# GpSimd's scatters of the sorted tokens' rows: two per scan step in steps 0 to 27 in place of one per step in steps 0 to 55

## The chip, the cores and the metric

The kernel runs on one NeuronCore of a Trainium2 chip. The metric is the device time of one execution in microseconds (us). The engines that the text names are PE (TensorE, matmuls), DVE (VectorE), ACT (ScalarE), POOL (GpSimd), and SP, the engine whose queue issues most of the plain DMAs. Each runs its own list of instructions in order; they meet only at semaphores.

## The reference, cut to what matters

The input x is 8 sequences of 512 tokens of 128 values. After a layer norm it goes through two branches, whose product is added to x:

```python
xn = _layernorm(x, axis=-1)
s = _L0_attn_ref(xn, ...)      # a state-space layer
g = _silu(_L0_ffn_ref(xn, ...))  # a mixture of experts
return x + s * g

# in the state-space layer: 512 steps, one after another
def step(state, bc):
    b_t, c_t = bc
    s = state @ A_bar + b_t
    s = _layernorm(s, ln_st_g, ln_st_b)
    return (s, c_t * s)

# in the mixture: every token goes to 2 of 8 experts
topw, topi = jax.lax.top_k(logits, 2)
h = gelu(einsum('bsd,edh->ebsh', xn, ew1) + eb1)
eo = einsum('ebsh,ehd->ebsd', h, ew2) + eb2
moe_out = einsum('bsd,bse->bsd', eo, w_dense)
for i in range(3):
    moe_out = moe_out @ expm(gens[i])
```

## The kernel before

**The scan.** Every sequence is cut in 16 segments of 32 steps, so that 128 segments run side by side, one on each partition. The segments' starting states are found by repetition: 5 rounds, the first of 20 steps, the others of 32. Together these are 148 scan steps, t = 0 to 147 (`STEPS`), and everything else of the main part is hung on this counter. Each of the five engines has its own loop over t, in which it does its share of the step and then what else is listed for that t. A step is a DVE transpose of the state (L949), 8 small PE products (L1047, semaphore `product`), a reciprocal root and a multiply-add on DVE (L961). DVE's next step waits for PE's `product`; PE's waits for DVE's transpose. At the end of a round (t = 19, 51, 83, 115) there is a boundary with two more products (L1052, L1053).

**The experts.** Each token has two copies, one per expert that it goes to. The front part works out for each copy a row in a table sorted by expert, `sorted_rows` in device memory, one table for each half of the tokens. GpSimd writes the rows there: a `scatter(i)` (L1682) is an indirect DMA that puts 128 rows of 129 values in their places. There are 64, numbers 0 to 31 for the first half and 32 to 63 for the second. `SCATTER_LEAD` = 8 are issued before the scan, and then number 8 + t in step t, after a wait for that step's `product`, for t = 0 to 55.

From step 26 on (`FIRST_SLOT`) the sorted rows are worked on in 78 tiles of 128 rows, in "slots": 4 of every 5 steps (`SLOT_AT`). In the slot of tile j, PE transposes the rows of tile j (L1463, which waits for the DMA of the rows), does the first layer of tile j-2 (L1470) and the second of tile j-3 (L1480); ACT evacuates each (L1589, L1597) and copies the outcome of tile j-3 to one of five buffers, `rows_out` (L1604). One step later GpSimd sends these rows back with an indirect DMA, `rows_back` (L1699, to `token_rows`). ACT's copy of tile g waits until the DMA of tile g-5 has left the buffer (L1603).

Every third slot GpSimd also works out row numbers (`row_numbers`, L1692). The fifth step of each group holds other work of PE: a product for the abel branch (L1435) and for C (L1455) in steps 30, 45, 60, 75, 90, the gate (L1442) in steps 35, 50, 65, and transposes (L1450) in steps 40, 55, 70. So 15 steps make a full turn.

**The biases eb2.** A second small work of GpSimd lies in steps 20, 21 and 22: `eb2_split` (L402) splits the rotated second bias into three bf16 parts, one per step, each after the step's scatter. ACT has the input ready in step 19 (L1620).

**SP's list.** SP runs in order, and around the first slot its list is:

```python
sp.wait_ge(sem("eb2_parts"), 5)                    # L298, GpSimd's splits
sp.dma_start(eb2_parts, ...)                       # L299
sp.wait_ge(sem("eb2_stored"), 16)                  # L301
sp.dma_start(experts[0:3, ...], eb2_parts ...)     # L302
...
sp.wait_ge(sem("eb2_stored"), 32)                  # L1774
for g in range(RECORDS): fetch(g)                  # 5 records of an expert's weights, L1743
for c in range(3): load_rows(c)                    # sorted rows, L1749
```

A record holds all of an expert's weights, the parts of eb2 among them, so no record is fetched before those have arrived. `load_rows(0)` waits for all 32 scatters of the first half (L1752); the second half's scatters are first asked for at the table's 40th tile and, by DVE, at the start of the last round (L953, t = 116).

Of the kernel before, what the change touches and what calls it, by code (L numbers as in the profile page):

```python
# [39 lines left out]
def build(nc, I, out):  # L40
    NB, T, H = I["L0_attn_x"].shape
    S = I["L0_attn_A"].shape[0]
    E, _, F = I["L0_ffn_ew1"].shape
    NROT = I["L0_ffn_gens"].shape[0]
    K = F // P
# [5 lines left out]
    Q = NS // HALVES  # L51
# [10 lines left out]
    with ExitStack() as ctx:  # L62
        sems = {}

        def sem(name):
            if name not in sems:
                sems[name] = ctx.enter_context(nc.semaphore(name))
            return sems[name]
# [333 lines left out]
        def eb2_split(pool, j):  # L402

            x = eb2r[:, :] if j == 0 else eb2_rest[:, j - 1]
            pool.wait_ge(sem("eb2_copied"), 1)
            if j:
                pool.wait_ge(sem("eb2_parts"), 2 * j)
            pool.tensor_copy(eb2_part[:, j, 0:W], x).then_inc(sem("eb2_parts"), 1)
            if j < 2:
                pool.wait_ge(sem("eb2_parts"), 2 * j + 1)  # L410
                pool.tensor_tensor(eb2_rest[:, j], x, eb2_part[:, j, 0:W], ALU.subtract).then_inc(sem("eb2_parts"), 1)
# [490 lines left out]
        def roots_before(r):  # L902

            return PER0 + (r - 1) * L if r else 1
# [225 lines left out]
        def fallback(eng, one_round, redo):  # L1130

            eng.wait_ge(sem("agreed"), 1)
            settled = eng.value_load(agreed[0:1, 0:1], min_val=0, max_val=1)
            with eng.If(settled < 1):
                if one_round is not None:
                    with eng.Fori(0, SEG) as r:
                        one_round(eng, r)
                redo(eng)
            eng.end_ifs()
# [9 lines left out]
        def round_of(t):  # L1149
            r, k = divmod(t + FIRST_STEP, L)  # L1150
            return r, k, t + 1 + r
# [20 lines left out]
        SCATTER_LEAD = 8  # L1172
# [13 lines left out]
        def value_steps(n):  # L1186
            if n >= SUMMED:
                return MIX_AT[n] + 5, MIX_AT[n] + 8
            return MIX_AT[n] + 5, MIX_AT[n] + 5 + (3 * SUB + VALUES_PER_STEP[n] - 1) // VALUES_PER_STEP[n]
# [3 lines left out]
        def scaled_part(act, n, part):  # L1193
            _, _, _, a, rest_g = factors(n)
            j = 3 * (n - SUMMED) + part
            if part == 0:
                act.wait_ge(sem("factor"), 5 * n + 5)
            if j >= 2:
                m, p = divmod(j - 2, 3)
                if p == 2:  # L1200
                    act.wait_ge(sem("ffn"), SUMMED + m + 1)
                else:
                    act.wait_ge(sem("summed"), 2 * m + p + 1)
            for s in range(SUB):
                row = pulls[:, n % 4, s, part, 0:P] if part < 2 else abel[:, n, s, :]
                scale = a[:, s, part:part + 1] if part < 2 else rest_g[:, s:s + 1]
                t = act.activation(scaled_rows[j % 2][:, s, :], row, ACT.Copy, scale=scale)  # L1207
            t.then_inc(sem("scaled"), 1)

        def summed_part(pool, n, part):  # L1210
            v = values[n % 4]
            j = 3 * (n - SUMMED) + part
            pool.wait_ge(sem("scaled"), j + 1)
            if part:
                pool.wait_ge(sem("summed"), 2 * (n - SUMMED) + part)
            else:
                pool.wait_ge(sem("mix_rows"), n + 1)
            pool.tensor_tensor(v, v, scaled_rows[j % 2], ALU.add).then_inc(sem("ffn" if part == 2 else "summed"), 1)  # L1218
# [95 lines left out]
        def normalise(eng, again, n):  # L1314
            r = Rho[:, n * SUB + 1:(n + 1) * SUB + 1]
            eng.tensor_tensor(state_rows(n), state_rows(n), r.unsqueeze(2).broadcast_to([P, SUB, S]), ALU.mult).then_inc(sem("normalised"), 1)
# [44 lines left out]
        def residual(pool, again, n):  # L1361
            pool.wait_ge(sem("gated_ssm"), NB * again + n + 1)
            pool.tensor_tensor(outb[:, n], outb[:, n], X[:, n * SUB:(n + 1) * SUB, :], ALU.add).then_inc(sem("final_rows"), 1)  # L1363
# [33 lines left out]
        def tail_at(t, first):  # L1397

            n, off = divmod(t - LAST - first, SUB)
            return n if off == 0 and 0 <= n < NB else None  # L1400

        with nc.Block() as block:
# [277 lines left out]
            @block.gpsimd  # L1680
            def _(pool):
                def scatter(i):  # L1682
                    h, i = divmod(i, 2 * Q)
                    q, j = h * Q + i // 2, i % 2
                    pool.indirect_dma_start(sorted_rows[h], bass.IndirectOffsetOnAxis(ap=slots[:, j, q:q + 1], axis=0), sort_rows[:, q, :], None)\  # L1685
                        .then_inc(sem(f"scattered{h}"), 16)

                def row_numbers(c):
                    mine = slice(c * CHUNK, (c + 1) * CHUNK)
                    here = slice((c % 3) * CHUNK, (c % 3 + 1) * CHUNK)  # L1690
                    pool.wait_ge(sem(f"rows_in{c % 3}"), 16 * (c // 3 + 1))
                    pool.tensor_tensor(token_rows_i[:, mine], row_numbers_in[:, here].squeeze(2), row_shift_i[:, mine], ALU.add)\  # L1692
                        .then_inc(sem("token_rows"), 1)

                def rows_back(g):
                    h = g // HALF_TILES
                    pool.wait_ge(sem("token_rows"), g // CHUNK + 1)
                    pool.wait_ge(sem("rows_copied_out"), g + 1)
                    pool.indirect_dma_start(token_rows[h], bass.IndirectOffsetOnAxis(ap=token_rows_i[:, g:g + 1], axis=0), rows_out[:, g % OUT_PLACES, :], None)\  # L1699
                        .then_inc(sem(f"rows_out{g % OUT_PLACES}"), 16)  # L1700

                front_gpsimd(pool)
                pool.sem_inc(sem("stored"), 2)
                pool.wait_ge(sem("rows_cleared"), 16 * HALVES)
                pool.wait_ge(sem("slots_ready"), 1)
                for i in range(SCATTER_LEAD):
                    scatter(i)
                for t in range(STEPS):
                    r, k, turn = round_of(t)
                    if SCATTER_LEAD + t < 4 * Q:  # L1710
                        pool.wait_ge(sem("product"), turn)
                        scatter(SCATTER_LEAD + t)
                    if EB2_AT < t <= EB2_AT + 3:
                        eb2_split(pool, t - EB2_AT - 1)
                    j = SLOT_AT.get(t - 1)
                    if j is not None and 3 <= j:
                        rows_back(j - 3)
                    j = SLOT_AT.get(t)
                    if j is not None and j < TILES and j % CHUNK == 0:
                        if j == 0:  # L1720
                            pool.wait_ge(sem("tables"), 10)
                        row_numbers(j // CHUNK)
                    for n in range(SUMMED, NB):
                        if value_steps(n)[0] <= t < value_steps(n)[1]:
                            summed_part(pool, n, t - value_steps(n)[0])
                    n = tail_at(t, 5)
                    if n is not None:
                        pool.wait_ge(sem("root"), roots_before(ROUNDS - 1) + (n + 1) * SUB)
                        normalise(pool, 0, n)
                    n = tail_at(t, 12)  # L1730
                    if n is not None:
                        residual(pool, 0, n)
                for t in range(STEPS, STEPS + 12):
                    for n in range(SUMMED, NB):
                        if value_steps(n)[0] <= t < value_steps(n)[1]:
                            summed_part(pool, n, t - value_steps(n)[0])
                for n in range(NB - 3, NB):
                    residual(pool, 0, n)
                fallback(pool, pool_round, pool_redo)
# [83 lines left out]
```

## Time and profile before

| | us |
|---|---|
| times of three runs | 409.48, 410.92, 415.42 (median 410.92) |
| the profiled execution's own time | 409.48 |
| its span, first to last instruction | 407.6 |
| what lies around the span | 1.9 |

The span has three parts: the front (to about 89 us), the scan with the experts (89 to 385 us), and the tail. Busy shares of an engine are means over all of these. The view of the chain that ended last follows the work back from the last instruction, at each step to what released it; the timeline lists an engine's instructions in order of time, with the idle time before each and what ended it, in brackets.

### The profile page before, as it was taken

To read this page: it belongs to the slowest core of one execution; us is meant where nothing else is said; L and a number is where in the kernel's file an instruction comes from. 1 tells how busy PE (TensorE), PEld (TensorE's weight loads), DVE (VectorE), ACT (ScalarE), POOL (GpSimd) and SP (SyncE) were. 2 spreads that over 40 slices of the span, in tenths; PEclk is the share of its full clock that TensorE was granted. 3 is DMA by queue.
4 is the path that set the end of the run, shared out by engine and by line. 5 is a ranking of instruction groups with operands and counts; after the bars stand their busy time and mean duration, and the time that the engine had idled before them with its cause. 6 is when DMAs were issued, how large, how long until landed. Compare 5 with 4: busy or idle time off the path is not lost.

```text
span 407.6 us, 11702 instructions
## 1 busy us (share of the span) xinstructions
PE 335.1 (82%) x4029; PEld 247.3 (61%) x4029; DVE 288.7 (71%) x1340; ACT 188.3 (46%) x559; POOL 216.2 (53%) x285
## 2 busy tenths in 40 slices
PE   1897973997888869997989998999997987969560
PEld 1676942775664547875857876877776764524340
DVE  2547489769876357886546666799997777897970
ACT  1217730102321336674547766677863652664410
POOL 8408950715555337777778544445443463273820
PEclk9999995699986679999899999999999999975965
DMA  8199910401110254766566669856554317010001
GB/s 253 23 198 176 169 55 0 143 19 36 41 35 30 81 177 159 244 210 205 188 194 207 208 202 283 305 187 219 193 188 142 144 35 259 4 53 2 26 35 48
DMA packets 44157, 54.80 MB, mean 134 GB/s; under 512 B 6840, under 2 KB 28767, under 8 KB 44095
## 3 DMA queue, kind: packets, MB, share of 16 engines
q1 hardware_dynamic: 38975, 42.52, 36.5%
q0 software_dynamic: 4544, 9.39, 7.1%
q10 hardware_dynamic: 576, 2.10, 1.5%
q8 instruction: 35, 0.57, 0.6%
q14 instruction: 27, 0.22, 0.2%
HBM read 14.15 MB, written 16.63 MB: 76 GB/s over the span
## 4 chain that ended last, share of the span: by engine, by line
PE 44%; DVE 33%; issue 7%; POOL 5%; DMA 4%; ACT 2%; SPq 1%; POOLq 0%; DVEq 0%; ACTq 0%
PE bank L1470 8%; PE bank L1047 8%; PE bank L1480 6%; DVE wT L949 4%; DVE roots L914 3%; DVE sqj L938 3%; DVE ring L961 3%; PE bank L465 2%; DVE Rho L916 2%; PE bank L492 2%; PE bank L419 2%; DMA token_rows<-rows_out,token_rows_i 2%; PE bank L1485 2%; DVE xpad L1254 2%; PE bank L1463 2%
## 5 line engine op out<-in xcount | busy, mean ns | idle before, releaser
L1699 POOL DMA_INDIRECT token_rows<-rows_out,token_rows_i x78 | 75.4, 967 | 65.2 <-ACT rows_out L1604 40.7
L1685 POOL DMA_INDIRECT sorted_rows<-late,slots x64 | 63.8, 997 | 62.1 <-PE bank L1047 39.8
L1047 PE MATMUL bank<-Mrep,wT 32*32 32x64 f32 x2368 | 66.7, 228 | 19.5 <-DVE wT L949 18.5
L1047 PEld LDWEIGHTS bank<-Mrep,wT 32*32 32x32 f32 x2368 | 42.7, 108 | 55.4 <-issue 52.7
L1597 ACT ACTIVATE desk<-bank,record 128x128 f32<-128x128 f32 x156 | 48.8, 365 | 33.3 <-PE bank L1470 32.4
L961 DVE SCALAR_TENSOR_TENSOR ring<-bank,Rho,Dv 128x64 f32<-128x64 f32 x112 | 31.6, 282 | 38.3 <-PE bank L1047 36.1
L1470 PE MATMUL bank<-desk,record 128*128 128x128 f32 x312 | 57.6, 309 | 0.0
L1480 PE MATMUL bank<-record,desk 128*128 128x129 f32 x312 | 48.9, 280 | 0.0
L1470 PEld LDWEIGHTS bank<-desk,record 128*128 128x128 f32 x312 | 42.4, 197 | 7.4 <-issue 0.9
L1480 PEld LDWEIGHTS bank<-record,desk 128*128 128x128 f32 x312 | 42.0, 195 | 0.1
L1589 ACT ACTIVATE desk<-bank,cols 128x128 f32<-128x128 f32 x78 | 36.0, 461 | 3.1 <-PE bank L1463 3.1
L1485 PE MATMUL bank<-bias,ones 128*128 128x512 bf16 x116 | 35.8, 417 | 0.0
L949 DVE STREAM_TRANSPOSE wT<-ring 128x64 f32<-128x64 f32 x112 | 27.4, 245 | 3.6
L1604 ACT COPY rows_out<-bank 128x129 f32<-128x129 f32 x78 | 21.3, 273 | 16.6 <-DMA token_rows<-rows_out,token_rows_i 13.5
L1463 PE MATMUL bank<-ident,desk 128*128 128x128 f32 x78 | 22.5, 288 | 6.4 <-ACT desk L1589 3.4
L1218 POOL TENSOR_TENSOR xpad<-xpad,desk 128x512 f32<-128x512 f32 x12 | 17.1, 1423 | 18.8 <-ACT desk L1207 18.5
L914 DVE SCALAR_TENSOR_TENSOR roots<-z_all 128x1 f32<-128x1 f32 x96 | 19.6, 204 | 3.3
L916 DVE SCALAR_TENSOR_TENSOR Rho<-roots,Rho 128x1 f32<-128x1 f32 x96 | 19.4, 202 | 3.3
L938 DVE CUSTOM_DVE_ANT_0 sqj<-ring,guess 128x64 f32<-128x64 f32 x64 | 19.8, 309 | 0.1
L1481 PE MATMUL bank<-record,ones 128*128 128x129 bf16 x78 | 17.5, 224 | 0.0
L1485 PEld LDWEIGHTS bank<-bias,ones 128*128 128x128 bf16 x116 | 10.1, 102 | 11.6 <-issue 3.1
L1363 POOL TENSOR_TENSOR xT<-xT,X 128x512 f32<-128x512 f32 x8 | 10.1, 1263 | 12.9 <-DVE xT L1358 12.9
(327 smaller groups left out, 669.1 us busy)
## 6 DMA issues: line engine op xcount, KB each, us to landing
record<-experts SPq DMA_DIRECT2D x78, 290.5 KB
sorted_rows<-zero_rows SPq DMA_DIRECT2D x2, 2515.5 KB, 24.9
desk<-sorted_rows SPq DMA_DIRECT2D x26, 193.5 KB
pulls<-token_rows SPq DMA_DIRECT2D x8, 516.0 KB, 5.9
X<-in_L_attn_x ACTq DMA_DIRECT2D x4, 512.0 KB, 5.5
out<-xT SPq DMA_DIRECT2D x8, 256.0 KB, 2.4
token_rows<-rows_out,token_rows_i POOLq DMA_INDIRECT x78
experts<-in_L_ffn_ew SPq DMA_DIRECT2D x1, 1024.0 KB, 25.9
```

Of the source, the lines that this page charges most:

```text
L914: dve.scalar_tensor_tensor(out=w_now, in0=z, scalar=linear, in1=z, op0=ALU.add, op1=ALU.mult).then_inc(sem("root_w"), 1)
L938: dve.tensor_tensor_reduce(sqj[:, :], prev, prev, guess_scale[:, k:k + 1], guess_eps[:, k:k + 1], ALU.mult, ALU.add, z)\
L949: dve.transpose(wT[:, :], prev).then_inc(sem("state_T"), 1)
L961: dve.scalar_tensor_tensor(out=state(r, k), in0=psY, scalar=Rho[:, k:k + 1], in1=Dv[:, k, :], op0=ALU.mult, op1=ALU.add).then_inc(sem("sta ...
L1047: t = pe.matmul(psY[q], wT[q, 32 * c:32 * c + 32], Mrep[q, c, :], start=(c == 0), stop=(c == 1))
L1470: t = pe.matmul(hidden_bank(g)[:, k * P:(k + 1) * P], w[:, k * P:(k + 1) * P], rows_T[:, g % 2, :], start=True, stop=True)
L1480: pe.matmul(o, hidden[:, g % 2, k, :], w[k], start=(k == 0), stop=False)
L1485: pe.matmul(banks[bank][:, :], ones_all3[:, :], bias_all3[:, 1].rearrange("p s h -> p (s h)"), start=True, stop=True)
L1589: act.activation(rows_T[:, g % 2, :], bank_in[:, 0:P], ACT.Identity, scale=col["ln_gamma"], bias=col["ln_beta"]).then_inc(sem("rows_T"), 1)
L1597: t = act.activation(hidden[:, g % 2, k, :], hidden_bank(g)[:, k * P:(k + 1) * P], ACT.Gelu, bias=bias[:, k:k + 1])
L1685: pool.indirect_dma_start(sorted_rows[h], bass.IndirectOffsetOnAxis(ap=slots[:, j, q:q + 1], axis=0), sort_rows[:, q, :], None)\
L1699: pool.indirect_dma_start(token_rows[h], bass.IndirectOffsetOnAxis(ap=token_rows_i[:, g:g + 1], axis=0), rows_out[:, g % OUT_PLACES, :], N ...
```

## The change

Only GpSimd's loop changes. In steps 0 to 27 it waits for the step's `product` once and then issues two scatters, numbers 8 + 2t and 9 + 2t. From step 28 on it issues none. The scatters' number, order, data and semaphores stay, and so do the other engines' lists.

```diff
                 for t in range(STEPS):
                     r, k, turn = round_of(t)
-                    if SCATTER_LEAD + t < 4 * Q:
+                    if SCATTER_LEAD + 2 * t < 4 * Q:
                         pool.wait_ge(sem("product"), turn)
-                        scatter(SCATTER_LEAD + t)
+                        scatter(SCATTER_LEAD + 2 * t)
+                        scatter(SCATTER_LEAD + 2 * t + 1)
                     if EB2_AT < t <= EB2_AT + 3:
                         eb2_split(pool, t - EB2_AT - 1)
```

Q is 16, so 4 * Q is 64; EB2_AT is 19.

## Rows read from the trace of the kernel before

**Rows 1.** The page: engines' busy time and share; the chain by engine.
```profile
PE 335.1 (82%) x4029; PEld 247.3 (61%) x4029; DVE 288.7 (71%) x1340; ACT 188.3 (46%) x559; POOL 216.2 (53%) x285
PE 44%; DVE 33%; issue 7%; POOL 5%; DMA 4%; ACT 2%; SPq 1%; POOLq 0%; DVEq 0%; ACTq 0%
```

**Rows 2.** Chain of waits, 128 to 149 us: start us, us, what.
```profile
128.22 0.96 POOL sorted_rows L1685
...
134.97 0.29 POOL eb_part L408
135.28 1.24 DMA eb_parts<-eb_part
136.59 1.50 DMA experts<-eb_parts
...
144.57 3.40 DMA desk<-sorted_rows
148.02 0.47 PE bank L1463
```

**Rows 3.** PE's timeline around its wait for the first rows (step 26).
```profile
148.02 0.47 PE L1463 MATMUL bank<-ident,desk 128*128 128x128 f32 x1 [2.82 <-DMA desk<-sorted_rows]
```

**Rows 4.** Who waited for whom, SP's queue: in total, times, longest.
```profile
SPq L299 <- POOL eb_part L408: 58.7, 1, 58.7
```

**Rows 5.** POOL's timeline: a lead scatter, step 0, split 0, later.
```profile
81.62 0.95 POOL L1685 DMA_INDIRECT sorted_rows<-late,slots  x1 [0.31 <-issue]
89.81 0.96 POOL L1685 DMA_INDIRECT sorted_rows<-late,slots  x1 [7.24 <-PE bank L1047]
129.19 0.28 POOL L408 CAST eb_part<-eb2r 8x129 bf16<-8x129 f32 x1
129.56 0.42 POOL L411 TENSOR_TENSOR eb_rest<-eb2r,eb_part 8x129 f32<-8x129 f32 x1
130.82 1.03 POOL L1685 DMA_INDIRECT sorted_rows<-late,slots  x1 [0.85 <-PE bank L1047]
...
181.91 0.98 POOL L1685 DMA_INDIRECT sorted_rows<-late,slots  x1 [0.17 <-PE bank L1047]
```

**Rows 6.** POOL by line, 154.9 to 214.8 us: busy, mean ns; idle before.
```profile
L1685 POOL DMA_INDIRECT sorted_rows<-late,slots x26 | 25.1, 964 | 7.8 <-issue 4.5 <-ACT rows_out L1604 2.0 <-PE bank L1047 1.4
L1699 POOL DMA_INDIRECT token_rows<-rows_out,token_rows_i x21 | 20.1, 958 | 6.4 <-issue 5.8 <-ACT rows_out L1604 0.6
```

**Rows 7.** PE's timeline: L1435 of steps 30, 45, 60, 75, 90.
```profile
154.62 1.12 PE L1435 MATMUL bank<-xT,abel_in 128*128 128x512 f32 x2
179.43 1.13 PE L1435 MATMUL bank<-xT,abel_in 128*128 128x512 f32 x2
211.66 1.13 PE L1435 MATMUL bank<-xT,abel_in 128*128 128x512 f32 x2
237.63 1.13 PE L1435 MATMUL bank<-xT,abel_in 128*128 128x512 f32 x2
265.27 1.13 PE L1435 MATMUL bank<-xT,abel_in 128*128 128x512 f32 x2
```

**Rows 8.** Who waited for whom, ACT: in total, times, longest.
```profile
ACT rows_out L1604 <- DMA token_rows<-rows_out,token_rows_i: 13.5, 9, 3.1
```

**Rows 9.** POOL's scatters by stretch: us, busy (x), PEclk, DMA share, GB/s.
```profile
70.00:83.00 13.00, 9.62 (x8) 0.67 0.36 118
89.00:127.00 38.00, 19.37 (x20) 0.95 0.12 37
```

**Rows 10.** Windows: us, PE, PEld, DVE, ACT, POOL busy, PEclk, DMA share, GB/s.
```profile
70.00:72.00 2.00, 1.43 (x7) 1.43 (x7) 2.00 (x4) 0.00 (x0) 1.19 (x1) 0.50 0.00 0
78.00:80.00 2.00, 2.00 (x16) 2.00 (x16) 1.17 (x4) 0.49 (x1) 1.70 (x2) 0.86 1.00 345
146.00:148.00 2.00, 0.00 (x0) 0.00 (x0) 0.72 (x6) 0.00 (x0) 0.46 (x1) 0.70 1.01 280
152.00:154.00 2.00, 2.00 (x24) 1.83 (x24) 1.47 (x9) 1.02 (x5) 1.14 (x2) 0.59 0.10 33
```

## The prediction

> **What bounds the kernel now.** I began with the page. By busy shares it is a PE kernel, and in the chain that ended last POOL holds only 5% [rows 1]. That share says little, since the change touches two short stretches, so I read the chain in order of time and looked for the places where POOL stands in it. There are two.
>
> The first is the start of the experts' work. Read [rows 2] from the bottom up: PE's first transpose of sorted rows waits for a DMA of rows, that one stands behind SP's five fetches of weight records, those behind two small DMAs of the parts of eb2, and those behind GpSimd's third split, which starts at 134.97. The splits stand in GpSimd's list behind the scatters of steps 20, 21 and 22. So the first slot begins when GpSimd has worked through its list to step 22, plus a fixed 12.8 us (148.02 less the split's end at 135.25). That SP really stands still for it is in [rows 4]: one wait of 58.7 us for exactly this instruction. PE reaches step 26 only a little earlier: it is done with that step's products at 145.20 and is idle for 2.82 us before the rows come [rows 3].
>
> The second is the stretch in which GpSimd has a scatter and a `rows_back` in the same step. From 154.9 to 214.8 us it issues 47 indirect DMAs [rows 6], of 0.96 us with 0.30 us between two of them; idle time that it spends waiting for another engine is 4.0 of 59.9 us. It is full. PE does not feel this at once, because five buffers lie between; but then ACT finds no free buffer, 9 times and 13.5 us in all [rows 8], and PE waits for ACT. How much PE loses is read from a mark that comes back every 15 steps, the product L1435 [rows 7]: steps 30 to 45 take 24.81 us, 45 to 60 32.23, 60 to 75 25.97, 75 to 90 27.64. The second and the fourth turn each hold a boundary between rounds (steps 51 and 83), the others none.
>
> **The change, part by part.**
>
> *What it takes out of the full stretch.* 28 scatters leave steps 28 to 55. GpSimd then has one `rows_back` per slot, 1.26 us against a slot step of PE of about 1.6 us (24.81 / 15 = 1.65), so it keeps up and the buffers come free in time. The turn of 45 to 60 should fall to that of 75 to 90, and the turn of 60 to 75 to that of 30 to 45: (32.23 - 27.64) + (25.97 - 24.81) = 4.59 + 1.16 = **5.75 us gained** [rows 7]. Nothing is gained in steps 30 to 45, where the buffers hide the queue already. From above the gain is bounded by all of ACT's waits, 13.5 us [rows 8], which would need each of them to have held PE up; from below by nothing, if another wait comes in their place. I take 5.75, since it is PE's own clock marks that show it.
>
> *What it puts into the early steps.* Up to step 20 the list now holds 42 scatters of the loop instead of 21. GpSimd never again waits for PE after step 0: two scatters cost 2 x 1.265 = 2.53 us, 0.96 us each and the gap of 0.30 us that also stands between lead scatters without any wait between them (0.31 ahead of the one at 81.62, [rows 5]); a scan step before step 20 takes less, (128.22 - 89.81) / 20 = 1.92 us [rows 2, 5]. So the list runs back to back from 89.81:
>
> - end of step 20's second scatter: 89.81 + 41 x 1.265 + 0.96 = 142.64;
> - split 0, from 129.19 to 129.98 in the rows, 0.79, and a gap of 0.17 to the next scatter, as at 181.91, where it stands behind a compute instruction [rows 5]: 143.6;
> - step 21: 1.03 (a scatter behind a compute instruction, [rows 5]) + 0.30 + 0.96 = 2.29: 145.9; split 1 and gap 0.96: 146.85;
> - step 22: 2.29: 149.15; the cast of split 2, 0.28: 149.45.
>
> Before, it ended at 134.97 + 0.28 = 135.25 [rows 2]. The split comes **14.2 us later**. SP, the two small DMAs, the fetches and the rows come behind it with their old 12.8 us, so the rows are there at 162.2.
>
> *What hides it, and what not.* PE's 2.82 us of idle time before the rows are not a cover: they are already inside the 12.8 us, because the rows set the 148.02, not PE. Other work for PE is not at hand, for its list is in order and stands at L1463 of step 26. DVE is blocked too: it needs the next `product`. So all 14.2 us come out as idle time of PE, 145.2 to 162.2. Nothing waits for a scatter itself: the first half's last one, number 31, is now issued in step 11 (before in step 23), and the second half is asked for much later. GpSimd's other duties behind the splits: scatters of steps 23 to 26 (8 x 1.265 = 10.1) end by 159.7, before the rows that `row_numbers(0)` waits for; the two of step 27 are done some 2.5 us after step 27's product, before the first `rows_back` in step 30. No queue is left when the slots begin.
>
> *Scatters beside the fetches.* From the third split to the rows' arrival GpSimd now issues about 12.8 / 1.265 = 10 scatters instead of the 4 in the trace. A window of 2 us that holds the traffic of about one scatter shows a DMA share of 0.10 (152 to 154 us, [rows 10]), so six more hold all engines for 6 x 0.2 = 1.2 us at most, and only the last 2 us before the rows have the DMA engines full (share 1.01, 146 to 148 us, [rows 10]). I take **0.4 us**, with bounds 0 and 1.2.
>
> *TensorE's clock.* After its idle time PE came back at 0.5 of the granted clock (1.2 of 2.4 GHz), and 152 to 154 us is the first window that is partly above it [rows 10]: some 5 us at the low level. After the idle time ahead of 70.57 us the low level lasted to the window 78 to 80, some 8 us [rows 10]. The longer idle time of the changed kernel may cost 3 us more at half speed, +1.5 us, or nothing. I take 0.
>
> **Sum.** 14.2 + 0.4 + 0 - 5.75 = +8.85 us. On the profiled execution's 409.48 that is **418.3 us**, 2.2% more. The median of the runs shown lies 1.4 us higher, at 410.92, and would give 419.8. The mechanism's own range: the early part 14.2 to 16.9 (14.2 + 1.2 + 1.5), the gain from 4.6 (the turn of 45 to 60 alone) to 9.6 (halfway to ACT's 13.5): +4.6 to +12.3, so 414.1 to 421.8.
>
> **Rivals.**
>
> *The gain is far larger (no change).* If ACT's 13.5 us of waits [rows 8] all stood on PE's path, the sum would be 14.2 + 0.4 - 13.5 = +1.1, 410.6 us. For it: the waits are there, and the scan stands still with them. Against it: PE's marks show 5.75 in the same steps. Chance 0.13.
>
> *The pair goes out faster (the other side).* The sum rests on the gap of 0.30 us inside a pair. If two scatters behind one wait followed each other without it, 23 gaps up to step 22 would go, 7.0 us: 14.2 + 0.4 - 7.0 - 5.75 = +1.85, 411.3 us; if the gap vanished everywhere, 46 x 0.305 = 14.0 and the sum is -5.15, 404.3 us, faster. The sign turns where a scatter's pitch falls below 1.265 - 8.85 / 46 = 1.07 us. Against it stand the lead scatters, which have no wait between them and still the gap [rows 5]. Chance 0.05.
>
> *Denser scatters meet DVE and grow.* The 8 lead scatters took 9.62 / 8 = 1.20 us each, beside a DVE that was busy without a break in 70 to 72 us [rows 10]; the 20 in the scan took 19.37 / 20 = 0.97 [rows 9]. At 1.20 the 46 scatters up to step 22 would take 46 x 0.24 = 11 us more: 409.48 + 8.85 + 11 = 429 us. Against it: the scan's DVE instructions are short, and GpSimd was busy beside them half the time without harm. Chance 0.07. The Trainium skill, "SBUF — State Buffer", section "SBUF: two separate sides", warns of this kind of case: a DMA that GpSimd issues needs its descriptors written by GpSimd, which is locked out while certain DVE instructions hold a shared port. By that rule denser scatters cost more; the scan's rows so far do not bear it out, the lead's may.
>
> **How the numbers follow.** The forecast's mechanism has 0.75, the rivals 0.13, 0.05 and 0.07. I predict 418.3 us. About 2% of the time, 8.2 us, is what a measurement of this kernel can tell from no change. The sum lies just above it, so of the 0.75 I give 0.45 to slower by over 2% and 0.30 to a change below that. Slower: 0.45 + 0.07 = 0.52. Within 2%: 0.30 + 0.13 + 0.03 of the fast pair = 0.46. Faster by over 2%: 0.02. The range that holds the time 8 times in 10 reaches into the larger gain on the one side and a little past the mechanism's own upper end on the other, toward the grown scatters: 412 to 423 us.
>
> **What would show it.** In the changed kernel's trace: the third cast L408 at about 149.2 us, with POOL free of waits for `product` after step 0; the rows' DMA and PE's first L1463 at about 162.5, with some 17 us of idle time before it; no ACT wait for `rows_out`; L1435 at distances of about 24.8, 27.6, 24.8 and 27.6 us; everything behind step 65 as before, about 9 us later. Wrong would be: a first L1463 before 155 us (the splits did not set it), or a turn of 45 to 60 that stays above 30 us (POOL was not its bound).

## The result, and the profile after

The changed kernel takes 422.9 us (median of 12 runs, 421.75 to 426.1), the kernel before 413.28 us beside it (median of 12, 409.48 to 417.33). The ratio is 1.026, 95% interval 1.022 to 1.031: slower by 2.6%, which is some 10.7 us on the 409.48 that the prediction started from. The kernel before varies by up to 11 us from one execution to the next, and the ratios here leave the slowest executions of each kernel out, so a ratio and two medians need not agree.

The profiled execution took 422.9 us, with a span of 421.1; before it was 409.48, with a span of 407.6. The two spans differ by 13.5 us.

The page's head (engines' busy time; the chain that ended last, by engine) answers to [rows 1]. Busy times hardly move, since no work was added. Only the span grows:

```profile
span 421.1 us, 11702 instructions
PE 333.7 (79%) x4029; PEld 248.0 (59%) x4029; DVE 288.3 (68%) x1340; ACT 188.5 (45%) x559; POOL 217.0 (52%) x285
PE 48%; DVE 33%; issue 7%; POOL 5%; DMA 3%; SPq 1%; ACT 1%; POOLq 0%; DVEq 0%; ACTq 0%
```

The chain of waits around the first slot (start, us, what), which answers to [rows 2]: the same chain, 16 us later. The third split starts at 150.99 in place of 134.97:

```profile
149.73 0.30 issue
150.03 0.96 POOL sorted_rows L1685
150.99 0.29 POOL eb_part L408
151.30 1.26 DMA eb_parts<-eb_part
152.63 1.56 DMA experts<-eb_parts
...
161.05 3.18 DMA desk<-sorted_rows
...
164.27 0.47 PE bank L1463
```

PE's timeline (start, us, engine, line, operation, in brackets the idle time before it and what ended it) answers to [rows 3]. PE is idle for 21.94 us before the rows:

```profile
164.27 0.47 PE L1463 MATMUL bank<-ident,desk 128*128 128x128 f32 x1 [21.94 <-DMA desk<-sorted_rows]
```

The view of who waited for whom (who, for whom, us in all, count, longest) answers to [rows 4] for SP's queue. Its one wait for the third split grows from 58.7 to 74.3 us:

```profile
SPq L299 <- POOL eb_part L408: 74.3, 1, 74.3
```

PE's mark L1435 in steps 30, 45, 60, 75 and 90 answers to [rows 7]. The turns of 15 steps are 24.92, 28.75, 24.84 and 29.29 us, where before they were 24.81, 32.23, 25.97 and 27.64:

```profile
171.63 1.24 PE L1435 MATMUL bank<-xT,abel_in 128*128 128x512 f32 x2
196.55 1.13 PE L1435 MATMUL bank<-xT,abel_in 128*128 128x512 f32 x2
225.30 1.12 PE L1435 MATMUL bank<-xT,abel_in 128*128 128x512 f32 x2
250.14 1.12 PE L1435 MATMUL bank<-xT,abel_in 128*128 128x512 f32 x2
279.43 1.12 PE L1435 MATMUL bank<-xT,abel_in 128*128 128x512 f32 x2
```

ACT's waits for a free `rows_out`, 13.5 us in 9 waits in [rows 8], are gone from the view of who waited for whom. What is left ahead of that copy is a wait for PE:

```profile
ACT rows_out L1604 <- PE bank L1481: 3.1, 4, 2.5
```

The 13.5 us between the two profiled spans add up as follows:

| part | us | from |
|---|---|---|
| first L1463 later | +16.25 | 164.27 - 148.02 |
| of it: front longer | +0.79 | first scatter of the loop 90.60, before 89.81 |
| of it: list of GpSimd to the third split | +15.23 | 150.99 - 90.60 = 60.39, before 45.16 |
| of it: split to rows | +0.23 | 13.28, before 13.05 |
| first L1463 to step 30 | +0.76 | 7.36, before 6.60 |
| steps 30 to 90 | -2.85 | 107.80, before 110.65 |
| step 90 to the end | -0.66 | 141.67, before 142.33 |

### The profile page after: what moved, and what is told of

It reads as the page before. It is cut to its first block, busy times and chain, and to the rows that moved or that the text cites. A ratio compares the mean times of both kernels' runs of the same rounds, so it can differ in the third digit from the quotient of the medians.

```text
span 421.1 us, 11702 instructions
## 1 busy us (share of the span) xinstructions
PE 333.7 (79%) x4029; PEld 248.0 (59%) x4029; DVE 288.3 (68%) x1340; ACT 188.5 (45%) x559; POOL 217.0 (52%) x285
## 4 chain that ended last, share of the span: by engine, by line
PE 48%; DVE 33%; issue 7%; POOL 5%; DMA 3%; SPq 1%; ACT 1%; POOLq 0%; DVEq 0%; ACTq 0%
PE bank L1470 9%; PE bank L1047 8%; PE bank L1480 6%; POOL sorted_rows L1685 4%; DVE wT L949 4%; DVE sqj L938 3%; DVE roots L914 3%; DVE ring L961 3%; PE bank L419 3%; PE bank L465 2%; PE bank L492 2%; DVE Rho L916 2%; PE bank L482 2%; PE bank L1463 2%; DVE xpad L1254 2%
## 5 line engine op out<-in xcount | busy, mean ns | idle before, releaser
L1463 PE MATMUL bank<-ident,desk 128*128 128x128 f32 x78 | 22.3, 286 | 22.1 <-DMA desk<-sorted_rows 21.9
L1463 PEld LDWEIGHTS bank<-ident,desk 128*128 128x128 f32 x78 | 11.6, 149 | 22.6 <-DMA desk<-sorted_rows 22.1
L914 DVE SCALAR_TENSOR_TENSOR roots<-z_all 128x1 f32<-128x1 f32 x96 | 18.0, 187 | 3.3
```

The costliest lines, as they stand in the source:

```text
L1463: pe.transpose(bank_in[:, 0:P], rows_in[:, g % (3 * CHUNK), 0:P], ident[:, :]).then_inc(sem("rows_seen"), 1)
```

## The experiments

Nearly all of the theory is in two terms: a loss at the first slot, because the splits stand behind the scatters in GpSimd's list, and a gain in steps 30 to 90, because GpSimd is no longer full there. The rivals: the scatters' density does the harm by itself; the emptied stretch is worth nothing. All ratios are against the kernel before on the same chip.

**e1: the changed kernel, splits on VectorE.** The lines taken out stand in GpSimd's program, the lines added in VectorE's `while_waiting`.

```diff
-                    if EB2_AT < t <= EB2_AT + 3:
-                        eb2_split(pool, t - EB2_AT - 1)
...
+                    if EB2_AT < t <= EB2_AT + 3:
+                        eb2_split(dve, t - EB2_AT - 1)
```

> The changed kernel with the three splits of eb2 moved from GpSimd's list to VectorE's (in the same steps 20 to 22), so that nothing that SP waits for stands behind the 42 scatters. Theory (the splits' place behind the scatters sets the first slot): the first L1463 falls from 164.3 us to where PE itself arrives, 142 to 146 us; turns of 15 steps stay short (about 24.9, 28, 24.9 us, in place of 32.2 for the second turn in the kernel before); the time is 7 to 9 us below the kernel before. Rival (denser scatters themselves slow the fetches or the scan, whatever the splits do): the first L1463 stays above 155 us and the time above that of before.

Measured: 406.43 us, ratio 0.985 (0.975 to 0.995). PE's timeline of e1:

```profile
146.15 0.33 PE L1463 MATMUL bank<-ident,desk 128*128 128x128 f32 x1
170.08 0.71 PE L1470 MATMUL bank<-desk,record 128*128 128x128 f32 x4 [1.59 <-DMA record<-experts]
```

SP's queue in e1's view of who waited for whom:

```profile
SPq L1756 <- POOL token_rows_i L1694: 7.5, 1, 7.5
```

The first L1463 comes with no wait at all, with the same two scatters per step. Density is not what held it up; the place of the splits is. The turns are 27.58, 28.81, 24.83 and 27.58 us. The first of them is 2.8 us longer than expected: GpSimd comes to its row numbers only behind the 56 scatters, SP waits 7.5 us for them in its fourth load of rows, its fetches of records stand behind that, and PE waits for two records (1.04 and 1.59 us). So the two scatters per step have a second price, which the changed kernel's late start hid. That is why the time fell by 5 to 6 us and not by 7 to 9.

**e2: the kernel before, splits on VectorE.** The same edit without the denser scatters.

> The kernel before (one scatter per step) with the splits on VectorE. Theory: the first L1463 comes at 145 to 146 us in place of 148.0, set by PE's own arrival, so 2 to 3 us; the full stretch of GpSimd stays, with the second turn at about 32 us. Time 1 to 3 us below before. What e1 is faster than this run is then the worth of the emptied stretch, 4.6 to 5.8 us. Rival (the emptied stretch is worth nothing, PE was held by something else): e1 and e2 have the same time.

Measured: 409.45 us, ratio 0.992 (0.987 to 0.997). PE's timeline:

```profile
142.75 0.48 PE L1463 MATMUL bank<-ident,desk 128*128 128x128 f32 x1 [3.75 <-DMA desk<-sorted_rows]
...
212.81 0.33 PE L1463 MATMUL bank<-ident,desk 128*128 128x128 f32 x1 [2.50 <-ACT desk L1589]
```

The first slot is 5.3 us earlier than before, but not for the reason that was expected. PE still waits 3.75 us for the rows, and these still follow the third split, which starts at 129.84 on VectorE in place of 134.97. Of these 5.1 us, 3.8 come from the scan itself, which is ahead in this execution: the products of step 22 start at 129.21 in place of 132.98, and from 128 to 138 us the granted clock is 1.00 where the kernel before had 0.50. So the splits' own place is worth some 1.4 us. The time falls by some 3 us: the full stretch takes 114.00 us for steps 30 to 90, with a wait of 2.5 us for ACT at 212.81. e1 needs 108.80 for them, with 2.6 us of waits for records in it. In this pair of traces the emptied stretch is worth about 5 us, against the rival that it is worth nothing; the times alone differ by only 3 us, with intervals that overlap.

**e3: the kernel before, with late splits only.** The two buffers of the additions, set up ahead of the loop, are left out here.

```diff
+                    if t == EB2_AT + 1:
+                        for i in range(11):
+                            pool.tensor_tensor(idle_now[:, :], idle_a[:, :], idle_a[:, :], ALU.add).then_inc(sem("idle"), 1)
+                            pool.wait_ge(sem("idle"), i + 2)
                     if EB2_AT < t <= EB2_AT + 3:
```

> The kernel before, its scatters as they were, but with 11 idle additions of 128x512 on GpSimd ahead of the first split (about 1.3 to 1.5 us each), so the splits are late by some 15 us as in the changed kernel, with no denser scatters and no relief later. Theory: the first L1463 is late by as much as the third split, and PE stands idle for it; the second turn stays near 32 us; the time is 14 to 17 us above before. Rival (the loss came from the scatters' density): less than 5 us above before.

Measured: five times between 418.43 and 430.14 us, median 426.27; the ratio of 1.018 (1.005 to 1.030) rests on the two lowest. The additions followed each other every 1.11 us, so the third split was 10.4 us late and not 15, and the first slot 10.15 us late (158.17). The place of the loss is as expected. Its size is not settled by this run: the times spread over 12 us, and the later full stretch varies too much from one execution to the next. That is why e5 repeats it in a kernel without a full stretch.

**e4: another pace.** One and two scatters in turn to step 19, all splits in step 20 ahead of the scatters, two per step in steps 20 to 25, then one in every other step. The lines of GpSimd's loop that these replace are left out.

```diff
+        SCATTERS_AT = [1 + t % 2 for t in range(20)] + [2] * 6
+        while sum(SCATTERS_AT) < 4 * Q - SCATTER_LEAD:
+            SCATTERS_AT.append((len(SCATTERS_AT) + 1) % 2)
...
+                    if t == EB2_AT + 1:
+                        for j in range(3):
+                            eb2_split(pool, j)
+                    if SCATTERS_AT[t]:
+                        pool.wait_ge(sem("product"), turn)
+                        for i in range(sum(SCATTERS_AT[:t]), sum(SCATTERS_AT[:t + 1])):
+                            scatter(SCATTER_LEAD + i)
```

> The changed kernel with another pace: one and two scatters in turn in steps 0 to 19 (30 of them, what GpSimd has time for), all three splits in step 20 ahead of that step's scatters, two scatters per step in steps 20 to 25 while PE waits for rows, and the last 14 one in every other step from step 26. Theory: third split at about 131 us, first L1463 at 143 to 146 us, GpSimd less full from step 28, second turn 28 to 30 us; time 5 to 8 us below before. Rival (splits do not set the first slot): no earlier first L1463 than 148.

Measured: 404.67 us, ratio 0.980 (0.971 to 0.989). The third split starts at 130.78, the first rows' transpose at 144.86 after a wait of 0.67 us. The scatters' work is the same; only the order of scatters and splits in GpSimd's list differs from the changed kernel's, and the time is 18 us apart. No wait of ACT for a buffer is left, and still the turn of steps 45 to 60 takes 30.21 us. e9 and e10 look into that.

**e5: e4 with late splits.** Twelve idle additions of the kind in e3 ahead of the splits.

> e4, which has no buffer waits later, with 12 idle additions on GpSimd (1.11 us each in e3) ahead of its splits: the lateness of the splits alone, 13.3 us, measured in a kernel whose later stretch is not full. Theory: the third split and the first L1463 come 13.3 us later than in e4 (at 144 and 158 us), all of it is idle time of PE, and the time is 12.5 to 15 us above e4 (404.7 us), so about 418. Rival (part of the idle time is given back later): less than 10 us above e4.

Measured: 416.16 us, ratio 1.012 (1.008 to 1.016); 11.5 us above e4. The third split starts at 143.07, 12.3 us later than in e4; the rows' way from there was shorter by 1.3, so the first slot is 10.97 us later. PE's timeline (L1469 is L1463 here):

```profile
155.83 0.47 PE L1469 MATMUL bank<-ident,desk 128*128 128x128 f32 x1 [10.99 <-DMA desk<-sorted_rows]
```

None of it is given back, as far as single executions show: 10.97 us at the first slot, 11.5 us in the times at the end. That is less than the 12.5 to 15 us expected, as the lateness was less too. In between the executions scatter: at step 90 this execution is 13.1 us behind that of e4. This is the mechanism of the changed kernel's loss, measured by itself.

**e6: the changed kernel, VectorE's tables ahead of the scan.**

```diff
-                    if t < 10:
-                        tile_tables(dve, t)
-                    elif t == ROTATED:
+                    if t == ROTATED:
...
+                for part in range(10):
+                    tile_tables(dve, part)
                 first_start(dve)
```

> The changed kernel with VectorE's ten table instructions moved from scan steps 0 to 9 to ahead of the scan, so that GpSimd's scatters of the loop meet none of them. Theory (the four scatters above 0.98 us in the changed kernel, 1.53, 1.46, 1.03 and 1.00 us, met VectorE's L841): all scatters of the loop up to step 20 take 0.95 to 0.98 us, and from the first of them to the third split's start it is 59.2 to 59.4 us in place of 60.4. The time is some 3 to 5 us above the changed kernel, since the front is longer. Rival (the growth comes from the scatters' density): grown scatters stay.

Measured: 428.07 us in one execution. From the first scatter of the loop (95.40) to the third split (155.74) it is 60.34 us, but one of the scatters waits 1.33 us for PE here, 1.03 more than the usual gap; without that it is 59.31, as the theory has it. In the changed kernel two scatters grew by about 0.5 us, each beside a table instruction of VectorE that started 0.10 or 0.17 us ahead of it. POOL's timeline of the changed kernel:

```profile
95.70 1.53 POOL L1685 DMA_INDIRECT sorted_rows<-late,slots  x1 [0.30 <-issue]
100.06 1.46 POOL L1685 DMA_INDIRECT sorted_rows<-late,slots  x1 [0.30 <-issue]
```

DVE's timeline of the changed kernel at the same places:

```profile
95.60 0.80 DVE L841 TENSOR_TENSOR record<-last_e,slot_at 128x624 f32<-128x624 f32 x1
99.89 0.80 DVE L841 TENSOR_TENSOR record<-last_e,slot_at 128x624 f32<-128x624 f32 x1
```

With the tables out of the way the 56 scatters of the loop take 54.0 us in place of 55.0, and none is above 0.98 us but the two behind the splits (1.03, as in the kernel before).

**e7: the changed kernel, PE kept busy while it waits for the rows.** 80 idle matmuls ahead of the first L1463 (`keep_warm(80, 1)` in slot 0).

> The changed kernel with 80 idle matmuls of 512 columns on PE (some 18 us) in the 22 us in which PE waits for the first rows, so that its granted clock does not fall. Theory (0.8 us and more of the loss is the low clock after the wait): from the first L1463 to step 30's L1435 it is 5.5 to 6.2 us in place of 7.36, and the time is 1 to 2 us below the changed kernel's 422.9. Rival (the clock costs nothing here): 7.3 us and no difference.

Measured: 421.56 us, ratio 1.020 (1.012 to 1.027), 1.3 us below the changed kernel. PE's timeline:

```profile
146.78 17.21 PE L1485 MATMUL bank<-bias,ones 128*128 128x512 bf16 x78 [0.16 <-issue]
164.51 0.33 PE L1463 MATMUL bank<-ident,desk 128*128 128x128 f32 x1 [0.52 <-DMA desk<-sorted_rows]
169.57 1.13 PE L1435 MATMUL bank<-xT,abel_in 128*128 128x512 f32 x2
```

From the first L1463 to step 30 it is 5.06 us in place of 7.36: the low clock after the wait costs 2.3 us here, of which the kernel before, at 6.60, has its share. The time shows less, and its interval overlaps the changed kernel's: at step 90 this execution is 5.1 us ahead, as its second and fourth turns take only 27.20 and 27.66 us, but it loses 3.2 us again behind step 90.

**e8: e4 with the splits on VectorE.**

> e4's pace with the splits on VectorE. Theory: the first slot is already set by PE's own arrival in e4, so the first L1463 stays at 144 to 146 us and the time within 2 us of e4. Rival (the splits still set it in e4): 2 to 3 us below e4.

Measured: 405.68 us, ratio 0.980 (0.973 to 0.987), within 1.0 us of e4. That agrees with the theory and does not prove it: on VectorE the third split starts at 131.66, 0.9 us later than in e4, and PE still waits 2.03 us for the rows (145.31). What an earlier split could give in e4 is read in e4 itself: PE's wait of 0.67 us.

**e9 and e10: PE kept busy at the rounds' boundaries,** in the changed kernel (e9) and in e4 (e10).

```diff
                     if k == L - 1:
+                        if 1 <= r <= 3:
+                            pe.wait_ge(sem("abel"), 2 * r + 2)
+                            keep_warm(7, 6)
                         tensor_boundary(pe, turn + 1)
```

> The changed kernel with 7 idle matmuls on PE (about 1.6 us) ahead of the boundary's products in steps 51, 83 and 115, while PE waits there for VectorE. Theory (the relieved turns stay above 27.6 us because the granted clock falls after the boundary): turns of steps 45 to 60 and 75 to 90 of 27 to 27.7 us in place of 28.75 and 29.29, time 2 to 4 us below 422.9. Rival (something else of GpSimd's or of the DMAs holds PE there): turns unchanged.

> e4 with the same 7 idle matmuls at its boundaries. Theory: the second turn falls from 30.2 to about 27.5 us and the time by 2 to 4 us to 401 to 403 us. Rival: no difference to 404.7 us.

Measured: e9 418.95 us, ratio 1.016 (1.009 to 1.024), 4.0 us below the changed kernel, with turns of 24.90, 27.20, 24.92 and 28.34. e10 398.82 us, ratio 0.967 (0.959 to 0.975), 5.9 us below e4 and more than expected, with a second turn of 27.36 in place of 30.21. The wait at the boundary of step 51 in PE's timeline of the changed kernel:

```profile
208.98 0.43 PE L1052 MATMUL bank<-ends,shift 128*128 128x64 f32 x2 [1.88 <-DVE ends L971]
```

The window of 2 us behind it (us, busy of PE, PEld, DVE, ACT, POOL, PEclk, DMA share, GB/s), in the view of busy time by windows of the changed kernel:

```profile
210.00:212.00 2.00, 2.00 (x21) 1.70 (x23) 0.46 (x3) 1.10 (x4) 0.00 (x0) 0.50 0.03 8
```

The same window of e9, by the same view:

```profile
210.00:212.00 2.00, 2.00 (x32) 1.75 (x31) 1.20 (x7) 1.25 (x5) 0.00 (x0) 1.00 0.00 0
```

In the changed kernel PE waits 1.88 us for VectorE's `ends` and then works on at half the clock; with the matmuls in that wait the clock stays full, and the turn is 1.55 us shorter. The clock need not fall there, though. e7 has the same wait with nothing in it; PE's timeline, and busy time by windows:

```profile
206.89 0.43 PE L1052 MATMUL bank<-ends,shift 128*128 128x64 f32 x2 [1.87 <-DVE ends L971]
208.00:210.00 2.00, 2.00 (x32) 1.75 (x31) 1.16 (x7) 1.44 (x6) 0.03 (x1) 1.00 0.03 12
```

Its second turn is 27.20 us too, its fourth 27.66. So the excess of the changed kernel's second turn over 27.2 us was the clock and no queue. In the fourth, where its clock is at 0.50 from 268 to 270 us, e9 gives back only 0.95 of 29.29 us although its clock stays full; there PE waits 0.49 us for a weight record:

```profile
270.48 0.71 PE L1470 MATMUL bank<-desk,record 128*128 128x128 f32 x4 [0.49 <-DMA record<-experts]
```

Between the profiled executions e9 gains 2.4 us in steps 30 to 90 and e10 2.8; in e10 another 4.9 us lie behind step 90, where e4's clock was at 0.50 behind the boundary of step 115 (308 to 314 us) and e10's was not. What the rest comes from is not shown. e10 is the fastest version here, 3.3% below the kernel before.

**e11: the kernel before once more.**

> The kernel before once more, for a second profiled execution: its times spread over 408.6 to 419.7 us and the one profiled took 409.5, near the fastest. Theory (the full stretch itself varies from execution to execution, so that the profiled one shows less than the usual loss): steps 30 to 90 take longer than 110.65 us where the time is longer, and the difference of the two times lies in those steps. Rival: steps 30 to 90 take 110 to 111 us, and the difference lies elsewhere (front or tail).

Measured: 412.52 us, 3.04 us above the execution profiled first. Steps 30 to 90 take 113.63 us, 2.98 more than the 110.65 of [rows 7]. The theory holds for this pair: the difference lies in the full stretch. PE's timeline of e11:

```profile
211.30 1.13 PE L1435 MATMUL bank<-xT,abel_in 128*128 128x512 f32 x2
218.80 0.48 PE L1463 MATMUL bank<-ident,desk 128*128 128x128 f32 x1 [2.90 <-ACT desk L1589]
240.96 1.13 PE L1435 MATMUL bank<-xT,abel_in 128*128 128x512 f32 x2
```

ACT's row in e11's view of who waited for whom:

```profile
ACT rows_out L1604 <- DMA token_rows<-rows_out,token_rows_i: 14.9, 9, 3.0
```

The window of 2 us behind that wait, in e11's view of busy time by windows (columns as in e9 and e10):

```profile
220.00:222.00 2.00, 2.00 (x24) 1.66 (x23) 0.93 (x6) 0.27 (x1) 1.39 (x3) 0.50 0.34 128
```

ACT's waits come to about the same sum as before (14.9 against 13.5), but here one of them reached PE as a wait of 2.9 us, and behind it the granted clock is at 0.50. The turn of steps 60 to 75 takes 29.66 us in place of 25.97, the one before it 31.51 in place of 32.23.

## Why the direction came out, and which size failed

The direction held likeliest, slower, is what came, by the mechanism that was named. The size did not: 422.9 us is at the upper edge of the range, five of the twelve times lie above its end of 423, and the profiled execution is 13.5 us longer than the one before where the sum had 8.85.

**The step that failed is the size of the gain, 5.75 us.** In steps 30 to 90 the changed kernel gains 2.85 us on the execution from which the sum was made. The relieved turn of steps 45 to 60 was priced by that of steps 75 to 90, 27.64 us, as though every boundary cost what that one did, and the term for TensorE's clock looked at the wait for the rows alone. But in that turn of the kernel before the clock had not fallen behind the boundary. In the changed kernel it fell at both, steps 51 and 83, and the turns took 28.75 and 29.29 us; with the clock full they take 27.20 and 27.66 (e7). These are 1.11 and 1.65 of the 2.90 us that are missing. Step by step:

- **What bounds the first slot: right.** The chain through SP to GpSimd's third split is there again, 16 us later. In every run here in which PE waits for the first rows, they come 12.8 to 14.1 us behind the third split, wherever that stands; e1 shows that without the splits behind them the same scatters hold up nothing there.
- **The list back to back: right, one term short.** GpSimd indeed issued from 90.60 on without a wait for PE to speak of, at a pitch of 1.26 us. From the first scatter of the loop to the third split the sum had 59.36 us (149.17 - 89.81); it was 60.39. The 1.03 us are in the main the two scatters that grew beside VectorE's L841, which e6 takes away. The third rival had the right mechanism for this, but at 11 us the wrong size: it meets two instructions, not all 46.
- **No cover: right.** PE was idle for 21.94 us: the 2.82 us of before, the 16.25 us of delay, and 2.9 us more because PE itself came earlier. e5 shows the loss one for one, 10.97 us at the slot and 11.5 at the end.
- **Scatters beside the fetches: right.** 0.4 us taken, 0.23 measured from split to rows, with 8 scatters in that time and not 10.
- **The front,** 0.79 us longer, was in no term and is no part of the change; e11's is 0.54 us longer with no change at all.
- **TensorE's clock after the wait: mis-sized.** Taken at 0, within 0 to 1.5; it was 0.76 from the first L1463 to step 30.
- **The turn of steps 60 to 75: right.** 1.16 us taken, 1.13 measured.

Together these differences make up the 4.65 us by which the sum fell short of 13.5: 2.90 (gain), 1.03 (list), 0.79 (front) and 0.76 (clock after the wait), less 0.17 (split to rows) and 0.66 (behind step 90).

**The basis.** The profiled execution of the kernel before had a mild full stretch; e11's takes 2.98 us more in it. Against e11's span of 410.6 the changed kernel's 421.1 is 10.5 us more, close to the timed difference of 10.7. On that basis steps 30 to 90 gain 5.83 us, nearly the 5.75 of the sum. That is luck: 7.58 us are gained in steps 45 to 75, partly because e11's clock fell there, and 1.64 lost in 75 to 90. The miss then lies in the loss, 16.65 us to step 30 (15.84 + 0.81) against 14.6.

Of the rivals, the larger gain (13.5 us) fell: ACT's waits went altogether, and PE got back less than half of that. The faster pair fell: 0.30 us stand between the two scatters of a pair. What stays open is in which executions the clock falls, at a boundary or in the full stretch: that was seen, and only the matmuls in the boundaries' waits (e9, e10) acted on it.

## What to carry to other kernels

Moving work to earlier steps in an in-order list delays whatever else stands in that list: look for the short instruction behind it that another engine waits for (here three splits of 0.3 to 0.8 us, which held the first weights and rows), and either put it first or on another engine. Fill a list only as far as it has idle time before its next deadline: 30 scatters to step 19 fitted, 40 did not, and the same scatters at the better pace, with the splits ahead of them, made the kernel 2% faster instead of 2.6% slower. And a gain read from one execution is read against the luck of that execution; compare stretches in a second profile before pricing it to a microsecond.

## What the runs showed of the hardware

Waits of PE of 1.9 us (changed kernel, boundary of step 51) and 2.9 us (e11, 218.80) were followed by a granted clock of 0.50, 1.2 of 2.4 GHz, though PE was busy again. The same wait of 1.87 us in e7 was not: the clock stayed at 1.00. At step 83 PE waits 1.56 us in the kernel before and 1.55 in the changed one, and the clock fell only in the second. So a short wait can cost more than its length, and its length alone does not tell whether it will. Idle matmuls in the three boundaries' waits went with times 4.0 us lower in the changed kernel and 5.9 us in e4.

A scatter of GpSimd grew from 0.96 to 1.46 and 1.53 us beside a VectorE `tensor_tensor` of 128x624 whose two inputs lie in SBUF (lines at e6). The ends of the instructions say more than their durations. These are pairs from VectorE's and GpSimd's timelines of the kernel before:

```profile
94.76 0.80 DVE L841 TENSOR_TENSOR record<-last_e,slot_at 128x624 f32<-128x624 f32 x1
95.21 1.18 POOL L1685 DMA_INDIRECT sorted_rows<-late,slots  x1 [1.07 <-PE bank L1047]
99.03 0.84 DVE L841 TENSOR_TENSOR record<-last_e,slot_at 128x624 f32<-128x624 f32 x1
99.04 0.96 POOL L1685 DMA_INDIRECT sorted_rows<-late,slots  x1 [1.18 <-PE bank L1047]
75.66 0.69 DVE L678 SCALAR_TENSOR_TENSOR gi<-gi,xaT 128x512 f32<-128x512 f32 x1
75.96 1.22 POOL L1685 DMA_INDIRECT sorted_rows<-late,slots  x1 [0.30 <-issue]
77.43 0.68 DVE L683 TENSOR_TENSOR Dv<-bank,bias_all 128x512 f32<-128x512 f32 x1
77.48 0.96 POOL L1685 DMA_INDIRECT sorted_rows<-late,slots  x1 [0.30 <-issue]
```

The scatters at 95.21 and 75.96 started while the VectorE instruction was running, and both end 0.83 us after its end, as the two grown ones of the changed kernel do (97.23 after 96.40, 101.52 after 100.69). The pair that started together, at 99.03 and 99.04, shows no growth of the scatter and 0.04 us more on L841. Beside L683, which has one of its inputs in PSUM (`bank`), the scatter takes its 0.96 us. The scatters ahead of the scan grew in this way, beside instructions like L678; in the scan only L841 was long enough to matter. So the third rival's price of 1.20 us per scatter did not carry over.

The Trainium skill, "SBUF — State Buffer", section "Who interferes with whom", says that such a VectorE instruction contends with a GpSimd instruction that reads SBUF, and infers that it does not hold up the writing of descriptors. The durations here, with L841 and without it (e6), show that a scatter, whose indices and rows lie in SBUF, is held up by it; the measurement decides.
